# Tokens between two attention passes in halves with resident expert weights, and a later transpose of a unit's output

## The diff under test

The 448 tokens are cut into two halves of 224 (units 0 to 3 and 4 to 7). The first half goes through output projection, layer norm and router inside the windows of units 5, 6 and 7 of the first pass. Then come the experts of the first half, with the output, layer norm and router of the second half between their chunks, and the experts of the second half, with layer norm, query projection and the 24 maximum tiles of unit 0 of the second pass between theirs. The queries of the second half are made in the first window of the second pass. Keys of units 0 and 1 and values of unit 0 of the second pass are made in the last two windows of the first pass. The weights of all eight experts are resident: two in their old place, three in the buffers of the normalised context, three in those of the probabilities. fc1 and its Gelu work on 224 columns, through two PSUM banks in place of four. The output is stored in two halves. The transpose of a unit's normalised output stands at step 11 of the window in place of step 9. The diff, cut to its core; the functions named in it that are not shown do for one half `h` what they did for all tokens:

```diff
+CHUNKS = E * CPE
+HT, HN = TT // 2, N // 2
...
-K_STEP, V_STEP, BACK_STEP, FORTH_STEP, CTX_STEP = 0, 4, 7, 9, STEPS - 3
+K_STEP, V_STEP, BACK_STEP, FORTH_STEP, CTX_STEP = 0, 4, 7, 11, STEPS - 3
...
+OUT_AT, LN_AT, ROUTER_AT, GATES_AT, B2_AT = (5, 10), (6, 9), (6, 11), (7, 9), (7, 11)
+LN5_AT, Q2_AT = (0, 9), (0, 11)
+TAIL_BACK, TAIL_FORTH, TAIL_OUT, TAIL_LN, TAIL_ROUTER, TAIL_GATES, TAIL_B2 = 1, 3, 5, 9, 11, 18, 20
+V0_LN, V0_Q, V0_MAX = 4, 6, 21
+V0_TILES = {i: ((2 * (i - 13), 2 * (i - 13) + 1) if i < 19 else (i - 7,)) for i in range(13, CHUNKS - 1)}
...
+        homes = ([moe[:, 2 * DFF * i:2 * DFF * (i + 1)] for i in range(2)]
+                 + [cxs[:, 2 * DFF * i:2 * DFF * (i + 1)] for i in range(3)]
+                 + [pts[:, 2 * DFF * i:2 * DFF * (i + 1)] for i in range(3)])
+        w1s = [home[:, 0:DFF] for home in homes]
+        w2s = [home[:, DFF:2 * DFF].rearrange("f (c d) -> f c d", d=D) for home in homes]
...
+            def load_expert(e):
+                w1 = w1T_in[bass.ds(e, 1)].rearrange("a i f -> (a i) f")
+                w2 = w2T_in[bass.ds(e, 1)].rearrange("a f c d -> (a f) c d")
+                sp.dma_start(w1s[e], w1).then_inc(ld_exp[e], 16)
+                sp.dma_start(w2s[e], w2).then_inc(ld_exp[e], 16)
...
+                if n.s == 0 and n.c >= 5:
+                    sp.wait_ge(xt_full, Unit(0, None, B - 1).count(3, 3))
+                    load_expert(n.c - 3)
+                if n.s == 1 and n.c == 1:
+                    load_qall(2)
...
+            restack(v0 + 1, 1)
+            sp.wait_ge(pv_done, Unit(0, None, B - 1).count(STEPS, STEPS))
+            for e in range(5, E):
+                load_expert(e)
             load_qall(1)
-            load_xT(v0 + 2)
             place(v0 + 1, 0)
-            restack(v0 + 1, 0)
+            place(v0 + 1, 1)
...
+            def gelu(h, i):
+                g = CHUNKS * h + i
+                act.wait_ge(fc1_full, g + 1)
+                wait(act, fc2_step, g + 1 - CPE)
+                nc.scalar.activation(h1[:, i % CPE], ST[:, 0, i % 2, 0:HN], ACT.Gelu,
+                                     bias=vec[:, B1_AT + i:B1_AT + i + 1]).then_inc(gelu_done, 1)
+            for h in range(2):
+                for i in range(FC1_AHEAD):
+                    gelu(h, i)
+                if h == 0:
+                    evac_po(last)
+                for i in range(CHUNKS):
+                    if i + FC1_AHEAD < CHUNKS:
+                        gelu(h, i + FC1_AHEAD)
+                    if h == 0 and i == TAIL_FORTH:
+                        evac_on(last, MI[:, 0:L])
+                    if h == 1 and i == V0_MAX:
+                        evac_mx(v0, 0)
+                        shift(v0, 0)
...
+            def add_expert(h, e):
+                dve.wait_ge(fc2_step, CHUNKS * h + CPE * (e + 1))
+                if e == 0:
+                    dve.wait_ge(gates_ready, h + 1)
+                    dve.wait_ge(b2_added, h + 1)
+                wait(dve, expert_added, E * h + e)
+                for t in range(HT):
+                    tile = HT * h + t
+                    last = nc.vector.scalar_tensor_tensor(
+                        out=xt[:, tile], in0=ST[0:TP, 1, e % 2, D * t:D * (t + 1)], scalar=gates[:, tile, e:e + 1],
+                        in1=xt[:, tile], op0=ALU.mult, op1=ALU.add)
+                last.then_inc(expert_added, 1)
...
+                    if n.s == 0 and (n.c, k) == OUT_AT:
+                        add_projection(1)
+                        token_stats(2)
+                    if n.s == 0 and (n.c, k) == (6, 2):
+                        token_normalise(2)
+                    if n.s == 0 and (n.c, k) == LN_AT:
+                        token_gain(2)
+                    if n.s == 0 and (n.c, k) == (7, 0):
+                        router_ranks(0)
+                    if n.s == 0 and (n.c, k) == (7, 5):
+                        router_gates(0)
+                    if n.s == 0 and (n.c, k) == GATES_AT:
+                        copy_gates(0)
+                    if n.s == 1 and (n.c, k) == (0, 2):
+                        token_stats(5)
+                    if n.s == 1 and (n.c, k) == (0, 8):
+                        token_normalise(5)
+                    if n.s == 1 and (n.c, k) == LN5_AT:
+                        token_gain(5)
+                    if n.s == 1 and (n.c, k) == Q2_AT:
+                        split_q(2)
+                    if n.s == 1 and (n.c, k) == OUT_AT:
+                        add_projection(3)
...
+            for i in range(CHUNKS):
+                if i == TAIL_BACK:
+                    normalise_unit(Unit(0, None, B - 1))
+                if i == TAIL_OUT:
+                    add_projection(2)
+                    token_stats(3)
+                    token_normalise(3)
+                if i == TAIL_LN:
+                    token_gain(3)
+                if i == TAIL_ROUTER:
+                    router_ranks(1)
+                    router_gates(1)
+                if i == TAIL_GATES:
+                    copy_gates(1)
+                if i == TAIL_B2:
+                    add_b2(1)
+                if i % CPE == CPE - 1:
+                    add_expert(0, i // CPE)
+            token_stats(4)
+            token_normalise(4)
+            for i in range(CHUNKS):
+                if i == V0_LN:
+                    token_gain(4)
+                if i == V0_Q:
+                    split_q(1)
+                    place_q(v0, 0)
+                    place_q(v0, 1)
+                for j in V0_TILES.get(i, ()):
+                    reduce_tile(v0, j)
                     if j == TILES // 2 - 1:
...
+                        max_parts(v0, 0)
+                if i % CPE == CPE - 1:
+                    add_expert(1, i // CPE)
...
+                    if n.s == 0 and (n.c, k) == OUT_AT:
+                        prev = project_out(1, (ont_evac, B // 2), prev)
+                    if n.s == 0 and (n.c, k) == LN_AT:
+                        prev = transpose_tokens(2, prev)
+                    if n.s == 0 and (n.c, k) == ROUTER_AT:
+                        prev = router(0, prev)
+                    if n.s == 0 and (n.c, k) == GATES_AT:
+                        prev = transpose_gates(0, prev)
+                    if n.s == 0 and (n.c, k) == B2_AT:
+                        prev = project_b2(0, prev)
+                    if n.s == 1 and (n.c, k) == LN5_AT:
+                        prev = transpose_tokens(5, prev)
+                    if n.s == 1 and (n.c, k) == Q2_AT:
+                        prev = project_q(2, 5, prev)
+                    if n.s == 1 and (n.c, k) == OUT_AT:
+                        prev = project_out(3, (ont_evac, B + B // 2), prev)
...
+            def fc1(h, i):
+                g = CHUNKS * h + i
+                if h == 0 and i % CPE == 0:
+                    pe.wait_ge(ld_exp[i // CPE], 32)
+                if g < FC1_AHEAD:
+                    pe.wait_ge(exp_done, last.count(STEPS, STEPS - 1))
+                else:
+                    pe.wait_ge(gelu_done, g + 1 - FC1_AHEAD)
+                if i == 0:
+                    pe.wait_ge(hT_ready, 3 + h)
+                mm(ST[:, 0, i % 2, 0:HN], w1s[i // CPE][:, D * (i % CPE):D * (i % CPE + 1)], hT[:, HN * h:HN * (h + 1)],
+                   start=True, stop=True).then_inc(fc1_full, 1)
+            def fc2(h, i):
+                e, c = i // CPE, i % CPE
+                pe.wait_ge(gelu_done, CHUNKS * h + i + 1)
+                if c == 0:
+                    wait(pe, expert_added, E * h + e - 1)
+                for t in range(HT):
+                    mm_of = mm(ST[0:TP, 1, e % 2, D * t:D * (t + 1)], h1[:, c, TP * t:TP * (t + 1)], w2s[e][:, c],
+                               start=(c == 0 and t == 0), stop=(c == CPE - 1), skip_group_check=True)
+                mm_of.then_inc(fc2_step, 1)
+            for i in range(FC1_AHEAD):
+                fc1(0, i)
+            values(last, STEPS - 2)
+            values(last, STEPS - 1)
+            for i in range(CHUNKS):
+                if i + FC1_AHEAD < CHUNKS:
+                    fc1(0, i + FC1_AHEAD)
+                fc2(0, i)
+                if i == TAIL_BACK:
+                    prev = output_back(last, prev)
+                if i == TAIL_FORTH:
+                    output_forth(last, MI[:, 0:L])
+                    prev = (ont_evac, B)
+                if i == TAIL_OUT:
+                    prev = project_out(2, (ont_evac, B), prev)
+                if i == TAIL_LN:
+                    prev = transpose_tokens(3, prev)
+                if i == TAIL_ROUTER:
+                    prev = router(1, prev)
+                if i == TAIL_GATES:
+                    prev = transpose_gates(1, prev)
+                if i == TAIL_B2:
+                    prev = project_b2(1, prev)
+            for i in range(FC1_AHEAD):
+                fc1(1, i)
+            for i in range(CHUNKS):
+                if i + FC1_AHEAD < CHUNKS:
+                    fc1(1, i + FC1_AHEAD)
+                fc2(1, i)
```

(155 more changed lines are left out.)

368 lines of the change are left out of this document (144 added, 224 removed).

## What the kernel has to compute

```python
q = _ln(latents, sa_ln_g, sa_ln_b)
x = latents + _mha(q, q, ...)                     # self attention, 16 heads of 8
qc = _ln(x, ca_q_ln_g, ca_q_ln_b)
kv = _ln(tokens, ca_kv_ln_g, ca_kv_ln_b)
x = x + _mha(qc, kv, ...)                         # pass 0: cross attention to ctx
h = _ln(x, ln_g, ln_b)                            # experts
logits = h @ rw.T + rb
vals, idx = jax.lax.top_k(logits, K)              # K = 2 of 8
gates = jax.nn.softmax(vals, axis=-1)
h1 = gelu(einsum('nd,efd->enf', hf, fc1_w) + fc1_b)   # 8 experts, 512 hidden
eo = einsum('enf,edf->end', h1, fc2_w) + fc2_b
x = x + (eo[idx_f, arange(N)] * gates_f).sum(axis=1)
xn = layer_norm(x, ln_gamma, ln_beta)             # pass 1: cross attention to raw ctx
q, k, v = xn @ bit_quant(Wq).T + bq, context @ bit_quant(Wk).T + bk, context @ bit_quant(Wv).T + bv
x = x + softmax(q k * SCALE) v @ bit_quant(Wo).T + bo
```

## The kernel as it stood

| | |
|---|---|
| median of 3 runs | 616.21 us (613.18 to 620.99) |
| profiled execution, its own time | 611.06 us |
| its span | 609.3 us |
| TensorE busy | 529.3 us, 87% |
| TensorE busy from 120 to 280 us, and from 440 to 600 us | 96% and 97% |
| VectorE busy | 391.1 us, 64% |
| ScalarE busy | 326.5 us, 54% |
| GpSimd busy | 218.6 us, 36% |

### Its profile

How to read it: one execution, slowest core, us unless ns; L and a number is a source line. 1 busy time by engine, 2 the same in 40 slices (tenths; PEclk the granted TensorE clock), 3 DMA queues, 4 the chain that set the end, 5 groups by cost and what they waited for, 6 DMA issues and landing times.

```text
span 609.3 us, 16157 instructions
## 1 busy us (share of the span) xinstructions
PE 529.3 (87%) x6582; PEld 375.6 (62%) x6582; DVE 391.1 (64%) x950; ACT 326.5 (54%) x495; POOL 218.6 (36%) x214
## 2 busy tenths in 40 slices
PE   0699848989999999999959898279999999999995
PEld 0487525656676767767637676145666766767674
DVE  5666368888887786777254112486777787877730
ACT  1166223657758677657623344025667676676572
POOL 3559644747594775400026001124041240330000
PEclk9899578999999999999968999577999999999997
DMA  4110644445544535551001820153547537453300
GB/s 155 40 53 2 156 96 89 130 98 136 118 137 111 135 82 142 112 143 62 3 0 37 227 80 15 47 130 78 138 99 184 123 92 177 105 138 85 79 2 16
DMA packets 36987, 58.66 MB, mean 96 GB/s; under 512 B 16308, under 2 KB 20524, under 8 KB 36916
## 3 DMA queue, kind: packets, MB, share of 16 engines
q1 hardware_dynamic: 36596, 57.60, 37.3%
q10 hardware_dynamic: 320, 0.06, 0.1%
HBM read 17.81 MB, written 0.23 MB: 30 GB/s over the span
## 4 chain that ended last, share of the span: by engine, by line
PE 50%; issue 20%; DVE 15%; POOL 6%; DMA 5%; SPq 2%; ACT 1%; POOLq 0%; DVEq 0%; ACTq 0%
PE SM L1210 11%; PE PO L1225 10%; DVE mxp L829 8%; PE ST L1182 8%; PE MI L1132 7%; PE MI L1122 5%; DMA cx<-in_ctx 2%; DVE ksplit L824 2%; POOL cx L480 2%; PE MI L1111 1%; DMA xT<-in_ctxT 1%; POOL kr L489 1%; POOL qbd L461 1%; DVE cstat L801 1%; PE SM L1297 1%
## 5 line engine op out<-in xcount | busy, mean ns | idle before, releaser
L829 DVE TENSOR_REDUCE mxp<-SM 112x1 f32<-112x500 f32 x364 | 236.5, 674 | 78.1 <-PE SM L1210 77.4
L626 ACT ACTIVATE PT<-ST 128x896 f32<-128x896 f32 x192 | 171.5, 912 | 30.1 <-PE ST L1182 29.4
L1210 PE MATMUL SM<-kst,qst 96*112 96x500 bf16 x364 | 143.2, 403 | 10.6 <-DVE mxp L829 9.4
L1182 PEld LDWEIGHTS ST<-qst,kst 98*128 98x128 bf16 x1536 | 94.9, 100 | 37.1 <-issue 10.4
L1182 PE MATMUL ST<-qst,kst 98*128 98x112 bf16 x1536 | 108.1, 214 | 4.0 <-DMA qst<-mrow 4.0
L489 POOL TENSOR_TENSOR kr<-kf,ksplit 128x500 f32<-128x500 f32 x48 | 55.3, 1155 | 135.6 <-ACT ksplit L592 135.6
L1225 PE MATMUL PO<-PT,vaug 125*32 125x112 f32 x3072 | 96.5, 264 | 2.1 <-ACT PT L626 1.5
L1225 PEld LDWEIGHTS PO<-PT,vaug 125*32 125x32 f32 x3072 | 70.3, 110 | 24.7 <-issue 15.4
L1210 PEld LDWEIGHTS SM<-kst,qst 96*112 96x112 bf16 x364 | 47.2, 131 | 44.9 <-DVE mxp L829 33.3
L604 ACT ACTIVATE vaug<-MI 125x512 f32<-125x512 f32 x48 | 28.7, 597 | 77.5 <-PE MI L1132 77.5
L494 POOL TENSOR_TENSOR ksplit<-kr,ksplit 128x500 bf16<-128x500 f32 x48 | 54.4, 1135 | 33.4 <-DVE ksplit L824 33.4
(11 more groups left out here) (131 smaller groups left out, 526.1 us busy)
## 6 DMA issues: line engine op xcount, KB each, us to landing
kst<-ksplit SPq DMA_DIRECT2D x192, 187.5 KB, 3.6
cx<-in_ctx SPq DMA_DIRECT2D x8, 750.0 KB
xT<-in_ctxT SPq DMA_DIRECT2D x8, 750.0 KB, 5.8
moe<-in_w1T SPq DMA_DIRECT2D x8, 256.0 KB, 2.9
moe<-in_w2T SPq DMA_DIRECT2D x8, 256.0 KB, 3.1
qall<-qsplit SPq DMA_DIRECT2D x12, 112.0 KB, 2.3
qst<-qall SPq DMA_DIRECT2D x56, 21.0 KB, 1.9
watt<-in_watt SPq DMA_DIRECT2D x1, 768.0 KB, 6.3
```

Source lines behind the costliest of these rows:

```text
L626: nc.scalar.activation(PT[:, k % PTB], ST[:, k % 2, :, 0:4 * PC], ACT.Exp, scale=SCALE).then_inc(exp_done, 1)
L829: nc.vector.tensor_reduce(mxp[:, j // 3, j % 3:j % 3 + 1], tile_bank(j, banks), AX.X, ALU.max).then_inc(sm_red, 1)
L1182: last = mm(ST[:, k % 2, cc, PC * p:PC * (p + 1)], kst[n.par][:, 4 * half + p, at:at + 128], qst[n.par][:, 4 * half + p], start=True, stop ...
L1210: mm(tile_bank(j, banks), qst[n.par][0:SROWS, j // 3], kst[n.par][0:SROWS, j // 3, at:at + THIRD], start=True, stop=True).then_inc(sm_full, 1)
```

## Timing with the edit

Faster: a run takes 3.0% less time than it did.

| | before | changed |
|---|---|---|
| median | 614.69 us (4 runs, 610.52 to 620.99) | 594.64 us (4 runs, 592.86 to 597.45) |
| ratio | | 0.970, 95% interval 0.962 to 0.978 |
| profiled execution, its own time; span | 611.06; 609.3 us | 597.45; 595.6 us |
| TensorE busy | 529.3 us, 87% | 526.0 us, 88% |
| VectorE busy | 391.1 us | 395.0 us |

The kernel is 20.1 us faster by the medians, and 3.0% by the ratio. 590 us with a range of 577 to 602 was forecast.

The account below looks back on a forecast made before the run. TensorE was taken to bound both passes (busy 96% and 97%), with the gain between them: -41 + 3 + 8 + 4 = -26 us on 616 us, so 590 us, 577 to 602 us in 8 of 10 cases.

Parts of the forecast that it names:

- TensorE bounds the passes, and 41 us at most can be had between them: Between the passes: 26 us of idle TensorE plus 15 us of missing clock, at most about 41 us to gain.
- fc1 in pieces of 224 columns costs 3 us more.: Experts: fc1 in 64 products of 224 columns for 32 of 448, which took 30.6 us; 3 us more.
- Two stalls among the experts, 8 us: Expert chunks: router chain from chunk 11 needed at 16, query chain from 6 needed at 12; 8 us for both.
- Fuller windows at the end of the first pass, 4 us, from router and norm steps between the maxima.: Last windows of the first pass: VectorE gets router and norm steps between the maxima; 4 us added.
- The later transpose is worth nothing.: Transpose of a unit's normalised output, moved later in the window: taken as nothing.
- The sum: Whole kernel: -41 + 3 + 8 + 4 = -26 us on the median of 616 us.

## Afterwards

### Why the prediction was right, and what it had wrong inside

**The main cause of the gain.** The kernel became 20 us faster (614.7 to 594.6 us by the medians; ratio 0.970, interval 0.962 to 0.978) because TensorE no longer stands still in the chains between the two passes. Before, 57 us (300 to 321 and 374 to 410 us of the trace) went by with 33 us of busy TensorE, part of it at half clock. Afterwards those steps run between expert products. That is shown from both sides: with the second half's chain of output, layer norm and router put behind the experts the kernel took 606.2 us, 12.4 us more; with the second pass's queries and maxima put behind the experts it took 613.5 us, 19.8 us more. Together this is 32 us, more than the gain, so without any cover the halving, which makes two chains out of one, should have been a loss; the two were not uncovered in one run. The keys and values that moved into the last windows of the first pass, and the resident expert weights, were not tried alone. Of the weights the traces show that before the change TensorE waited 1.7 us for one load of them, and afterwards for none.

**"TensorE bounds the passes, and 41 us at most can be had between them" (26 us idle, 15 us of missing clock).** The reading was right, and the bound was not reached. Between the start of unit 5 and the end of the second pass's first window, idle time fell from 29.8 to 18.5 us, by 11.3 us, and TensorE's busy time from 170.2 to 161.5 us, by 8.7 us. The second part is the clock: busy time times the missing clock, stretch by stretch, fell from 14.7 to 5.9 us. The granted clock was 0.72 and 0.69 in the two gaps before the change, at the lower level of 1.2 GHz for part of each, and 0.58 again in the 30 us behind the experts when their cover was taken away. The Trainium skill, "TensorE: Matmul & The Clock Gate", Part 1, says that "the default state is throttled, and activity releases the throttle". The traces agree.

**"fc1 in pieces of 224 columns costs 3 us more."** It cost nothing. Where nothing stood between them the chunks of half the tokens followed each other at 0.82 us. Twice that is 1.64 us, and the chunks of all tokens followed each other at 1.63 us before. Two chunks from TensorE's timeline, in the changed kernel and in the one before (start, us, what):

```profile
336.27 0.54 PE L1540 MATMUL ST<-hT,cxs 128*128 128x224 f32 x2
...
337.09 0.54 PE L1540 MATMUL ST<-hT,cxs 128*128 128x224 f32 x2
```

```profile
364.59 0.92 PE L1408 MATMUL ST<-hT,moe 128*128 128x448 f32 x2
...
366.22 0.92 PE L1408 MATMUL ST<-hT,moe 128*128 128x448 f32 x2
```

**"Two stalls among the experts, 8 us": the router at chunk 11 with its end needed at chunk 16, the queries at chunk 6 with their end needed at chunk 12.** Both came, and at those chunks: 2.6 us and 3.4 us, 6.0 us together. They come from the order of VectorE's program. The addition of an expert stands behind the gates, or behind the placing of the queries, and fc2 two experts on waits for it, since it writes to the buffer that this addition reads.

**"Fuller windows at the end of the first pass, 4 us, from router and norm steps between the maxima."** This is the step that failed, in its size and in its reason. The ternary weights of the second layer moved along with the keys that need them, from a window without maxima to the start of unit 5's window, which is full of them. The prediction did not price that move. VectorE is taken for 6.2 us in one piece, TensorE waits for the next maximum for 5.2 us, and the clock is at half for some us behind the wait. Unit 5's window took 32.8 us where it took 24.1 us. With the same arithmetic in small pieces between the maxima it took 27.0 us and the whole kernel 587.2 us, 6.5 us less than the changed kernel on the same chip. Moved alone in the kernel before, the block cost 9.2 us by the medians (612.9 to 622.1 us) and 6.5 us by the ratio (1.011, interval 1.004 to 1.018). The steps that the forecast did name for unit 5's window are within the 2.9 us that it still has over its old length. In the windows of units 6 and 7 moved keys and values stand beside them, and there their share was not separated.

**"The later transpose is worth nothing."** Right: with step 9 the kernel took 594.2 us, and the windows differ by 0 to 0.3 us each.

**The sum.** 26 us were forecast, 20 us measured. With the ternary block out of the way the kernel stood 25.9 us under the one before (613.1 and 587.2 us), the forecast figure. This agreement is partly luck. The 3 us for fc1 were not spent and the stalls were 2 us smaller than charged, but the sum took the whole bound of 41 us as gained, and that did not come. In the changed kernel 18.5 us of idle time and 5.9 us of missing clock are left between the start of unit 5 and the end of the second pass's first window. The ternary block accounts for some 6 us of these 24 and the two stalls for 6. The other 12 us or so are small waits and the low clock behind some of them, in every stretch: the first window of the second pass and unit 7's window have 2.1 and 2.3 us of idle TensorE. For them the sum had no term but the 4 us.

**What stays open.** In two of the traces of the changed kernel the window of unit 4 of the second pass was 2 and 5 us longer than its neighbours, with TensorE waiting 2.0 us in one of them for the 750 KB copy of the context of a later unit. That copy took 8.1 and 8.9 us to land there, and the same copy for the other units of that pass 5.7 to 7.4 us. The run with the ternary weights in pieces shows it too (8.5 us, a window 4 us longer), while the one with the transpose at step 9 and the two with a chain uncovered do not. Why it lands late was not tried. It explains nothing of the gain, and part of why the spans of the profiled executions of before and after are only 13.7 us apart. Another 3.6 us of that is the very first window of the first pass, 29.6 us before and 33.2 us after; it varies between 29.6 and 33.3 us over the traces of both kernels and of the runs made from them.

### What to carry to other kernels

When a bounding engine idles in chains of small dependent steps between two big phases, cut the data in two and let one half's dense products cover the other half's chain; the gain is the idle time plus the clock that the idle time cost, less what the doubled chains leave. List everything that has to move with it, small blocks on other engines too: here a block of VectorE of 4.6 us stood in a phase in which no one waited for VectorE; in a window where TensorE needs a result of VectorE about every microsecond it took 6.2 us and cost the kernel 6.5 us in one comparison and 9.2 us in the other. In pieces most of that came back. On in-order engines look at what stands behind each wait in the program: here an addition behind the gates held the products of two experts later.

### What the runs showed of the hardware that was not expected

Behind a wait of 5.2 us in the middle of a window that is otherwise full of products TensorE's granted clock was 0.62 over 7 us, most of that at 1.2 GHz, at the cost of 2.7 us of longer products, two thirds of the 4.1 us of idle time that the block added. Without the wait the clock stayed at 1.00. Shorter waits had this behind them in some executions only: in two traces of the changed kernel TensorE waited the same 2.6 us among the experts. In one the clock was 0.50 from 344 to 347 us, where the wait had ended at 342.7 us; in the other it was 1.00 over the whole 34 us of that half's experts.

An operation of VectorE on 128x128 values took 1.16 us in place of 0.28 us where a product of GpSimd stood beside it, in the changed kernel and also in the kernel before with the block moved. That is two things seen together; it was not tried apart.

GpSimd's power took 5.43 us for 112 x 32 values and 2.90 us for 112 x 16, nearly in proportion, so halving the tokens halved the longest single step of the router's chain.
